# Reordering the weight loads of a four-layer transformer on one DMA queue

## The edit

The early weights of layer 3 are issued before the bias rows, as soon as TensorE has made the first two `AR` products and the first `GR`. Layer 1's weights, two loads before, become three: the `qkv` part after the last modulation product, as before; the context, output and cross query parts after the first half's MLP output product of layer 0; the MLP part after the second half's. The load of layer 2 follows as before.

```diff
--- before.py
+++ after.py
@@ -413,7 +413,7 @@
         po = [bank[7][:, j * D:(j + 1) * D] for j in range(HALVES)]
 
         LOAD_NAMES = ("cond", "vec", "ada0", "x", "qkv0", "const", "mask", "ctx", "kv0", "attn0", "mlp0", "ada0b", "gbias", "ada1g", "ada1", "ada2",
-                      "rows", "rows3", "w1", "w1m", "w2", "w3early", "w3late", "w3second")
+                      "rows", "rows3", "w1", "w1r", "w1m", "w2", "w3early", "w3late", "w3second")
         landed = {n: sem(f"landed_{n}") for n in LOAD_NAMES}
         s_ident = sem("identity_made")
         s_zero = sem("padding_zeroed")
@@ -473,8 +473,8 @@
         rows_of = lambda quad: slice(32 * quad, 32 * quad + 32)
         B1 = {0: "L0_xcond_mlp_b1", 1: "L1_xcond_b_m1", 2: "L2_xcond_b_mlp1"}
         Q_BIAS = {(1, "QP"): "q1", (1, "QC"): "L1_xcond_b_q", (2, "QP"): "q2", (2, "QC"): "L2_xcond_b_qc"}
-        FOLD_OF = [("attn0", "mlp0"), ("w1", "w1m"), ("w2", "w2")]
-        WEIGHTS = {(1, "M"): "w1m", (0, "KP"): "qkv0", (0, "QP"): "qkv0", (0, "V"): "qkv0", (0, "KC"): "kv0", (0, "VC"): "kv0", (0, "QC"): "attn0", (0, "M"): "mlp0"}
+        FOLD_OF = [("attn0", "mlp0"), ("w1r", "w1m"), ("w2", "w2")]
+        WEIGHTS = {(1, "KC"): "w1r", (1, "VC"): "w1r", (1, "QC"): "w1r", (1, "M"): "w1m", (0, "KP"): "qkv0", (0, "QP"): "qkv0", (0, "V"): "qkv0", (0, "KC"): "kv0", (0, "VC"): "kv0", (0, "QC"): "attn0", (0, "M"): "mlp0"}
 
         def bank_of(t):
             return pj[PLACE[t] % RING]
@@ -572,15 +572,8 @@
             spread_gates(0)
             part(0, w_even, ("m1", "m2"), "mlp0")
             load("ada2", w_odd[:, ADA_SIZE[1]:ADA_SIZE[1] + ADA_SIZE[2]], a["ada2"])
-            rows = a["rows"].rearrange("(o n) d -> o n d", o=1)
-            n_rows = len(ROWS) - len(ROWS3)
-            load("rows", brow[:, :, :], rows[:, 0:n_rows].to_broadcast([P, n_rows, D]))
-            load("rows", rb[:, :], a["router_b"].rearrange("(o e) -> o e", o=1).to_broadcast([P, E_N]))
-            spread_gates(1)
-
-            wait_full(sp, [t for t in ORDER["P"] if t[1] in ("AR", "GR")][-1])
-            part(1, w_odd, ("qkv", "ckv", "so", "cq", "co"), "w1")
-            part(1, w_odd, ("m1", "m2"), "w1m")
+
+            wait_full(sp, [t for t in ORDER["P"] if t in ((0, "AR", 0, 0), (0, "AR", 1, 0), (0, "GR", 0, 0))][-1])
             load("w3early", w_more[:, 0:E1_AT], a["w3a"][:, 0:E1_AT])
             e1 = a["w3a"][:, E1_AT:G1_AT].rearrange("p (e k n) -> p e k n", k=6, n=RH)
             g1 = a["w3a"][:, G1_AT:G1_AT + 6 * D].rearrange("p (k n) -> p k n", n=D)
@@ -588,9 +581,20 @@
             load("w3early", W[3]["g1v"], g1[:, 2:4, :])
             second = size_of(W3_SECOND)
             load("w3early", w_r[:, :, :], a["w3b"][:, second + CT * D:second + CT * D + 6 * E_N].rearrange("p (k e) -> p k e", e=E_N))
-            sp.wait_ge(folded, FOLDED[0, "FW", 2, 0])
+            rows = a["rows"].rearrange("(o n) d -> o n d", o=1)
+            n_rows = len(ROWS) - len(ROWS3)
+            load("rows", brow[:, :, :], rows[:, 0:n_rows].to_broadcast([P, n_rows, D]))
+            load("rows", rb[:, :], a["router_b"].rearrange("(o e) -> o e", o=1).to_broadcast([P, E_N]))
+            spread_gates(1)
+
+            wait_full(sp, [t for t in ORDER["P"] if t[1] in ("AR", "GR")][-1])
+            part(1, w_odd, ("qkv",), "w1")
+            wait_full(sp, (0, "MO", 0, 0))
+            part(1, w_odd, ("ckv", "so", "cq", "co"), "w1r")
             for j in range(HALVES):
                 wait_full(sp, (0, "MO", 0, j))
+            part(1, w_odd, ("m1", "m2"), "w1m")
+            sp.wait_ge(folded, FOLDED[0, "FW", 2, 0])
             load("w2", w_even[:, 0:size_of(W_LAY[2])], a["w2"])
             for n in range(E_N + 1):
                 wait_full(sp, (3, "G", n, 0))
```

## The program it belongs to

```python
m = silu(mod) @ w_ada + b_ada            # nine vectors: shift, scale, gate for each of three steps
h = _self_attn(_ln(x) * (1 + sc_msa) + sh_msa, w_qkv, b_qkv, w_so, b_so)
x = x + h * g_msa
h = _topk_cross_attn(_ln(x) * (1 + sc_mca) + sh_mca, context, w_q, b_q, w_kv, b_kv, w_co, b_co)
x = x + h * g_mca
h = _swiglu(_ln(x) * (1 + sc_mlp) + sh_mlp, w_m1, b_m1, w_m2, b_m2)
x = x + h * g_mlp
```

## Baseline

| what | value |
|---|---|
| time, median of 3 | 293.61 us |
| profiled execution, its own time | 294.07 us |
| span of core 0, the slowest | 292.0 us |
| spans of cores 0 to 3 | 289.0 to 292.0 us |
| spans of cores 4 to 7 | 270.1 to 273.4 us |
| mean granted TensorE clock, cores 0 to 3 and 4 to 7 | 0.886 and 0.994 |
| TensorE busy on core 0 | 262.9 us (90%) |
| all HBM traffic of core 0 | 33.07 MB |
| layer 0's MLP output product of the first half, core 0 | starts 74.89, takes 3.88 us |
| the two loads of layer 1's weights, core 0 | issued at 63.47, to landing 13.9 us (2,048 KB) and 22.6 us (3,072 KB) |
| first fold of layer 1, core 0 | starts 80.69 |

### One profiled run, no edit

How to read it: one execution, slowest core, us unless ns; L and a number is a source line. 1 busy time by engine, 2 the same in 40 slices (tenths; PEclk the granted TensorE clock), 3 DMA queues, 4 the chain that set the end, 5 groups by cost and what they waited for, 6 DMA issues and landing times.

```text
span 292.0 us, 6265 instructions; the slowest of 8 cores (270.1 to 292.0 us)
## 1 busy us (share of the span) xinstructions
PE 262.9 (90%) x2188; PEld 211.2 (72%) x2188; DVE 174.0 (60%) x675; ACT 158.1 (54%) x615; POOL 72.2 (25%) x111
## 2 busy tenths in 40 slices
PE   0779999699889889999999997999999998999994
PEld 0554767577788768855698796657688797999993
DVE  2387997784334577799984235487756623423235
ACT  4116984696328564768593121577766934453521
POOL 4160030107460236354440505600010111000000
PEclk9997999999988885788888888888888899999999
DMA  6998697009996870000060003960000000000001
GB/s 149 319 278 314 147 338 301 1 5 248 324 309 272 288 291 0 3 1 0 18 237 3 0 0 89 298 244 2 1 3 2 2 0 0 2 0 3 0 0 36
DMA packets 7014, 33.07 MB, mean 113 GB/s; under 512 B 1779, under 2 KB 2888, under 8 KB 5832
## 3 DMA queue, kind: packets, MB, share of 16 engines
q1 hardware_dynamic: 6840, 32.69, 34.2%
q10 hardware_dynamic: 144, 0.00, 0.0%
HBM read 32.41 MB, written 0.27 MB: 112 GB/s over the span
## 4 chain that ended last, share of the span: by engine, by line
PE 77%; issue 8%; DVE 6%; DMA 3%; ACT 2%; POOL 2%; SPq 0%; ACTq 0%; DVEq 0%; POOLq 0%
PE bank L716 39%; PE bank L1009 10%; PE bank L860 8%; PE bank L988 5%; PE bank L1035 5%; PE bank L993 3%; DMA w_even<-in_w 3%; PE bank L744 2%; PE bank L807 1%; PE bank L833 1%; ACT hT L1053 1%; POOL rstd L632 1%; DVE xh L1226 1%; DVE hT L1248 1%; ACT probsT L1054 1%
## 5 line engine op out<-in xcount | busy, mean ns | idle before, releaser
L1137 ACT ACTIVATE probs<-bank,nmax 128x77 f32<-128x77 f32 (+2 forms) x192 | 68.1, 401 | 11.4 <-DVE nmax L1426 6.1
L632 POOL TENSOR_TENSOR rstd<-ve,mhalf 128x1 f32<-128x1 f32 (+1 forms) x21 | 11.6, 552 | 140.2 <-DVE ve L1199 140.2
L716 PE MATMUL bank<-hT,w_odd 128*128 128x128 f32 x288 | 43.0, 299 | 1.8 <-ACT hid L1094 1.1
L1009 PE MATMUL bank<-ident,probs 128*128 128x128 f32 (+1 forms) x256 | 40.3, 302 | 1.9 <-POOL probs L695 0.7
L1009 PEld LDWEIGHTS bank<-ident,probs 128*128 128x128 f32 (+1 forms) x256 | 31.8, 157 | 13.8 <-issue 7.2
L716 PEld LDWEIGHTS bank<-hT,w_odd 128*128 128x128 f32 x288 | 39.3, 213 | 2.4 <-issue 1.5
L716 PE MATMUL bank<-hT,w_even 128*128 128x128 f32 x224 | 32.5, 304 | 7.2 <-ACT hT L1053 3.3
L716 PEld LDWEIGHTS bank<-hT,w_even 128*128 128x128 f32 x224 | 30.1, 215 | 9.9 <-ACT hT L1053 4.2
L1137 ACT ACTIVATION_READ_ACCUMULATOR probs<-bank,nmax 128x1 f32 x160 | 36.2, 229 | 0.0
L1054 ACT ACTIVATE probsT<-bank 128x512 f32<-128x512 f32 (+1 forms) x36 | 21.0, 601 | 10.6 <-PE bank L1009 10.3
L1426 DVE TENSOR_REDUCE nmax<-bank 128x2 f32<-128x512 f32 (+2 forms) x32 | 19.0, 632 | 9.5 <-PE bank L993 4.9
(11 more groups left out here) (189 smaller groups left out, 473.0 us busy)
## 6 DMA issues: line engine op xcount, KB each, us to landing
w_even<-in_w SPq DMA_DIRECT2D x1, 4096.0 KB, 16.0
w_odd<-in_ada SPq DMA_DIRECT2D x2, 1536.0 KB, 16.7
w_odd<-in_w SPq DMA_DIRECT2D x1, 3072.0 KB, 22.6
w_odd<-in_w3a SPq DMA_DIRECT2D x2, 1536.0 KB, 10.9
w_even<-in_w SPq DMA_DIRECT2D x1, 2048.0 KB, 14.3
w_odd<-in_w SPq DMA_DIRECT2D x1, 2048.0 KB, 13.9
w_more<-in_ada SPq DMA_DIRECT2D x1, 1792.0 KB, 14.0
w_more<-in_w3b SPq DMA_DIRECT2D x1, 1792.0 KB, 7.1
```

The lines of the kernel that those rows point to most:

```text
L632: nc.gpsimd.tensor_tensor(rstd[0:rows, k:k + 1], ve[0:rows, k:k + 1], mhalf[0:rows, :], ALU.pow).then_inc(rstd_ready, 1)
L716: last = nc.tensor.matmul(dst, x, y, start=(n == 0), stop=(n == len(pairs) - 1))
L1009: last = nc.tensor.transpose(b_[0:keys, x * P:(x + 1) * P], probs[:, probs_slot(s), x * keys:(x + 1) * keys], ident[:, :])
L1137: last = nc.scalar.activation(probs[:, probs_slot(t), at], score_bank(t)[:, at], ACT.Exp, bias=nmax[:, maxima_slot(t), x:x + 1], scale=1.0 ...
```

## Forecast, written ahead of the run

TensorE was taken to bound the kernel, busy 8.94 of the 10 us from 80 to 90 on core 0. Direct sum 0 us, with only possible clock effects, gave 293.1 us, range 289.5 to 295.8.

## Timing with the edit

New time over old: 0.944, so faster.

The changed kernel takes 278.5 us (median of 4, 277.0 to 283.3); the kernel before, measured with it, 294.3 us (293.39 to 295.11). The ratio is 0.944, with an interval of 0.938 to 0.950: faster by 5.6%, where no change was forecast. The ratio compares the three executions of the changed kernel in which every core had a mean clock of 0.98 or more with the kernel before, in whose profiled execution one die had 0.886; the fourth, 283.3 us, had cores 2 and 3 at 0.96 and 0.95.

What follows compares the result with a forecast made beforehand.

Steps and rivals of the forecast that it cites:

- direct sum 0 us: Moved loads of layers 1 and 3: each lands early enough or only shifts GpSimd's folds before its next work; 0 us.
- The clock as what remains: TensorE's clock, 0.81 from 80: traffic moves out of 68 to 94; a fall 10 us later saves 1.9 us, possible, not shown.
- The rule of price: TensorE's clock at 0.81: each us by which the fall comes later saves about 0.19 us, 10 us giving 1.9 us.
- The way to a slower kernel: Traffic after 105 us keeps the clock at 0.71 for 20 us more: about 2.5 us, 296.0 us; chance of slower 0.20.
- The range: Whole kernel: 289.5 to 295.8 us around 293.1; chances 0.31 faster by over 0.5%, 0.49 within 0.5%, 0.20 slower.
- The strongest rival: Experiments' rival C: the clock's state is drawn by chance per execution or chip, whatever the loads; no chance stated.
- The second rival: Experiments' rival D: the gain is from load landing times or fewer waits; extra traffic still gives 277 to 281 us.

## Looking back

### Why the prediction was wrong

The main cause of the measured 5.6%, 294.3 to 278.5 us, is TensorE's granted clock. In the kernel before, the DMA queue is full (share 1.04) while TensorE is busy without a gap from 70 to 76 us; near 76 us the clock of two or more cores falls from 1.00 to 0.81, and in the first measurement, and on the last chip tried, it stays there until about 236 us. The change empties the queue in that stretch (share 0.00), and the clock there stays at 1.00. The run that shows it keeps the changed order and loads 4,352 KB of weights once more than needed, so that the queue is full again from 70 to 78 us: it took 294.75 us (13 executions), on a chip where the changed kernel took 277.93 (6) and the kernel before 293.74 (17).

The steps, one by one:

- *The moved loads make no engine late that matters, direct sum 0 us: borne out.* The bias rows were forecast to land near 59 us and landed at 57.4, ahead of the fold at 65.55. The first fold of layer 1 was forecast to slip to 84.5 us; it began at 81.68, having waited 3.72 us for its load, and was done before GpSimd's next work at 90.37. The MLP weights were forecast near 105 us and landed near 99; on core 1 the fold of the MLP weights waited 0.94 us. On a chip where the fall lasts about 14 us, all that the change moves and keeps off was worth 0.3%: 276.77 us against 277.64.
- *The clock as what remains: the right place, the wrong event.* The prediction allowed that the fall comes 10 us later and priced that at 10 x 0.19, 1.9 us. This is the step that failed: the new order was given the power to delay the fall, and not to prevent it. The fall did not move, it was not there. What it costs stood in the table of the kernel before: cores of one die with a clock of 0.994 had spans of 270.1 to 273.4 us, those with 0.886 had 289.0 to 292.0. That is 291.4 less 272.6, 18.8 us between the medians of the dies, running the same program. The price of "no fall" was there to be read, and I gave no chance to it.
- *The rule of price, 0.19 us for each us at 0.81: too high for a long stretch.* From about 77 to 236 us it would give 159 x 0.19, 30 us; the dies differ by 18.8, and TensorE's own busy time by 20.8 (262.9 against 242.1). I take the rest to be work that does not go by this clock, which no run shows by itself.
- *The way to a slower kernel, traffic after 105 us keeping the clock at 0.71: it did not occur, and rested on a misreading.* The clock was at 1.00 from 100 to 120 us on core 0, with a DMA share of 0.49. The 0.71 of the kernel before was a mean: 0.81, with a stretch at 0.50 from about 111 to 118 us. Such a stretch came in the changed kernel too, from about 132 to 138 us on core 1, with the queue idle (0.00). The 296.0 us forecast for this way was about 2.5 us on the measured 293.61, and lay outside the stated range.
- *The range, 289.5 to 295.8 us:* it was a range for a kernel whose fall stays. The measured time comes mostly in two levels, near 277 and near 294, and the range held only one. Executions without a long fall take about the same with either kernel (on the last chip 275.5 and 277.46 us before, a median of 277.9 after): what the change moved is how often the long fall comes.

The strongest rival was chance: that executions fall into one level or the other whatever the kernel does. It has a part. The changed kernel had the long fall in one of 6 executions on the last chip, and the kernel before was without it in 2 of 25. Within one execution of the kernel before, cores with a full queue (1.02 to 1.06) and TensorE as busy kept 1.00 beside two that fell. But 23 of 25 against 1 of 6, and 13 of 13 with the extra traffic, on the same chip at the same time, are not one probability. So the traffic makes the fall likely and is not enough for it alone. The second rival is that the times at which the loads land gave the gain. In the run with extra traffic they land later than in the changed kernel, and GpSimd's first fold of layer 1 waits 9.98 us in place of 3.72; but where the fall lasts 14 us that same kernel took 277.55 us against the changed kernel's 276.77, so the landings and the short fall together cost about 0.8 us there, against the 17 us here.

Each part of the change alone does not prevent the fall. With layer 3's early weights moved alone, and with layer 1's weights split alone, the queue was still full from 70 to 76 us (shares 1.04 and 0.98 on core 0), and the clock fell at 76 us. Those two ran on a chip with a short fall, so that they would take 293 us elsewhere is argued from the fall, not measured. Which microseconds of the traffic count is not pinned down: a load of 1,280 KB once more than needed kept the queue busy for 0.88 of the stretch on one core, and the profiled execution had no fall. Why one chip holds the lower clock for 14 us and another for 159 us stays open. Open too is where the rare long falls of the changed kernel begin, and why adding part of the traffic gave 3 long falls in 20 executions on a chip where the kernel before had none in 19.

### What to carry to other kernels

Before costing a reorder by waits alone, compare the granted clock of the cores: where cores running one program differ by 19 us and by 0.11 in clock, that difference is itself a term of the forecast, with its own chance. Look at what all engines and the DMA queue do in the few microseconds before the fall; a prefetch that nobody waits for can be tried outside a stretch in which TensorE has no gap. And repeat such a change on several chips: the same edit was worth 5.6 to 5.7% on two occasions and 0.3% on another.

### What the runs showed of the hardware

- The lowered clock was 0.81 of the full 2.4 GHz in every fall, and began between 75 and 78 us of the span in every profiled one. The page "TensorE: Matmul & The Clock Gate" of the Trainium skill, section "Seeing it yourself", tells of a peak-current limiter that takes a die to 13/16 of the clock once three of its cores run dense matmuls; the 0.81 agrees. Two things differ here. The changed kernel runs the same matmuls on all eight cores and mostly keeps 1.00, so DMA traffic beside them matters too. And part of a die can fall, in pairs of cores: in one execution of the kernel before, cores 4 and 5 had a clock of 0.885 and cores 6 and 7, on the same die, 0.999 and 1.000, with spans of 291.1, 290.7, 269.8 and 271.4 us.
- How long the clock stays down varied: to about 81 us on cores 4 and 5 and to about 91 us on cores 0 to 3 in the run with only layer 3's weights moved, and to about 235 us in the kernel before on the last chip. In the long case it outlasts the traffic by far: the queue is nearly idle from 220 to 234 us (0.01), and the clock is still 0.81.
- TensorE's lower level, 1.2 GHz (0.50), shows as a short stretch of its own, from about 132 to 138 us on core 1 of the changed kernel, which was the slowest core, at 277.8 us. Cores lowered to 0.81 have it too: from about 111 to 118 us on core 0 of the kernel before.
